# Five stages of a perceiver block: shared semaphore clears, load groups, query units ahead of their batch, and ReLU experts inside gated attention

## What was changed

- The clear of semaphores is dealt out to all five engines, and takes several stages' semaphores at once.
- Cross attention: one load semaphore becomes three (keys, queries, rest), with the loads reordered; the fill of the key stack is divided between VectorE and ScalarE; waits stand where their data is first used.
- Gated attention and the ReLU experts become one stage: the first expert tile's norm, turn and logits are made in the course of the last attention tile, the experts' PSUM banks are those of gated attention, their weights and rows are loaded during it, and the bias row is split into three bfloat16 parts and added by one matmul per pair. Weights of grouped attention use buffers of gated attention and are loaded from ScalarE's queue behind its last tile.
- Grouped attention: squares and rotations of the next batch's two query units are made at the end of a batch; one copy of values is moved; at the start the norm and the six angle steps are interleaved, with a semaphore of their own for the frequencies.
- Rotary attention: one load semaphore becomes three, with the loads reordered.

```diff
     def dma(self, name, per=1, credit=0):
         return self.sig(name, per, 16, credit)
 
-    def clear(self):
-
+    def clear(self, *others):
+
+        signals = [signal for space in (self, *others) for signal in space.signals]
         with self.nc.Block() as block:
             @block.gpsimd
             def _(g):
-                for signal in self.signals:
+                for signal in signals[0::5]:
                     g.sem_clear(signal.sem)
+
+            @block.sync
+            def _(sp):
+                for signal in signals[1::5]:
...
+            @block.tensor
+            def _(pe):
+                for signal in signals[4::5]:
+                    pe.sem_clear(signal.sem)
 
...
+        def fill_stack(copy, eng, parity_of_head, done):
+
+            eng.wait_ge(pair_row_set.sem, pair_row_set.at(0, 3))
+            for kind, lo, n in ((IMG_VER, 0, IMG), (TXT_VER, IMG, TXT)):
+                copy(k_stack[PEAK_ROWS, parity_of_head:H:2, lo:lo + n],
+                     pair_row[:, kind, :].unsqueeze(2).broadcast_to([16, PAIRS, n])).then_inc(done.sem, 1)
...
+                    sp.dma_start(bk[:, kind, :], A[f"L0_xattn_b_k{suffix}"]).then_inc(keys_loaded.sem, 16)
+                    sp.dma_start(gk[:, kind, :], A[f"L0_xattn_g_k{suffix}"]).then_inc(keys_loaded.sem, 16)
                 sp.dma_start(len_int[:, :], lens_in[0].broadcast_to([P, 1])).then_inc(len_loaded.sem, 16)
-
+                sp.dma_start(wq[:, :, :], A["L0_xattn_w_q"].rearrange("(c p) n -> p c n", p=P)).then_inc(queries_loaded.sem, 16)
+                sp.dma_start(bq[:, :], A["L0_xattn_b_q"]).then_inc(queries_loaded.sem, 16)
+                sp.dma_start(gq[:, :], A["L0_xattn_g_q"].broadcast_to([SEQ, DIM])).then_inc(queries_loaded.sem, 16)
+                for kind, suffix in enumerate(("_img", "")):
+                    sp.dma_start(wv[:, kind, :, :], A[f"L0_xattn_w_v{suffix}"].rearrange("(c p) n -> p c n", p=P)).then_inc(rest_loaded.sem, 16)
+                    sp.dma_start(bv[:, kind, :], A[f"L0_xattn_b_v{suffix}"]).then_inc(rest_loaded.sem, 16)
+                sp.dma_start(wo[:, :, :], A["L0_xattn_w_o"]).then_inc(rest_loaded.sem, 16)
+                sp.dma_start(bo[:, :], A["L0_xattn_b_o"]).then_inc(rest_loaded.sem, 16)
+                sp.dma_start(residual[:, :], x_in[0]).then_inc(residual_loaded.sem, 16)
...
             def _(a):
                 a.preload_act_table_set("natural_log_exp_and_others")
+                fill_stack(a.copy, a, 1, stack_set_odd)
                 a.wait_ge(N.eps_set.sem, N.eps_set.at(0))
                 a.wait_ge(eps_set.sem, eps_set.at(0))
-                a.wait_ge(loaded.sem, loaded.at(0, LOADS))
+                a.wait_ge(keys_loaded.sem, keys_loaded.at(0, 6))
...
                 head_parts = q_parts[:, :, :, :].rearrange("q c r e -> q c e r")
-                pe.wait_ge(loaded.sem, loaded.at(0, LOADS))
-                pe.wait_ge(v_setup.sem, v_setup.at(0, 4))
-                pe.wait_ge(stack_set.sem, stack_set.at(0, 4))
-                pe.wait_ge(ones_set.sem, ones_set.at(0, 3))
+                pe.wait_ge(keys_loaded.sem, keys_loaded.at(0, 6))
...
                     if j == 4:
+                        if isinstance(b, int):
+                            pe.wait_ge(v_setup.sem, v_setup.at(0, 3))
+                            pe.wait_ge(ones_set.sem, ones_set.at(0, 3))
+                            pe.wait_ge(stack_set_even.sem, stack_set_even.at(0, 2))
+                            pe.wait_ge(stack_set_odd.sem, stack_set_odd.at(0, 2))
+                            pe.wait_ge(rest_loaded.sem, rest_loaded.at(0, 6))
                         pe.wait_ge(qn_done.sem, qn_done.at(b))
...
-                v.wait_ge(loaded.sem, loaded.at(0, LOADS))
+                fill_stack(v.tensor_copy, v, 0, stack_set_even)
                 v.wait_ge(position_set.sem, position_set.at(0, 2))
-                v.wait_ge(ones_set.sem, ones_set.at(0, 3))
-
                 v.tensor_reduce(slot[:, :], K.ident[:, :].rearrange("p (d e) -> p e d", e=8), AX.X, ALU.add).then_inc(v_setup.sem, 1)
+                v.tensor_copy(ident_low[:, :], K.ident[0:SEQ, 0:SEQ]).then_inc(v_setup.sem, 1)
+                v.wait_ge(keys_loaded.sem, keys_loaded.at(0, 6))
+                v.wait_ge(queries_loaded.sem, queries_loaded.at(0, 3))
                 v.tensor_scalar(gq[:, :], gq[:, :], float(D) ** -0.5, None, ALU.mult).then_inc(v_setup.sem, 1)
-                v.tensor_tensor(bv_sum[:, :], bv[:, 0, :], bv[:, 1, :], ALU.add).then_inc(v_setup.sem, 1)
-                v.tensor_copy(ident_low[:, :], K.ident[0:SEQ, 0:SEQ]).then_inc(v_setup.sem, 1)
-                v.wait_ge(v_setup.sem, v_setup.at(0, 4))
+                v.wait_ge(v_setup.sem, v_setup.at(0, 3))
...
                 make_keys(0, 0)
+                v.wait_ge(rest_loaded.sem, rest_loaded.at(0, 6))
+                v.tensor_tensor(bv_sum[:, :], bv[:, 0, :], bv[:, 1, :], ALU.add).then_inc(v_setup.sem, 1)
+                v.wait_ge(v_setup.sem, v_setup.at(0, 4))
+                v.wait_ge(ones_set.sem, ones_set.at(0, 3))
                 trial(0, None)
...
+        flat = early.wqk[:, :, :].rearrange("p c n -> p (c n)")
+        self.wq = flat[:, 0:CH * H * D].rearrange("p (c n) -> p c n", c=CH)
+        self.wk = flat[:, CH * H * D:CH * (H + KV) * D].rearrange("p (c n) -> p c n", c=CH)
+        self.wv = early.wv
...
@@ -1131,11 +1170,11 @@
                     sp.dma_start(pos[:, CTX:ALL], A["draft_pos"][b].broadcast_to([P, SEQ])).then_inc(pos_loaded.sem, 16)
 
                 load_positions(0)
-                sp.dma_start(residual[:, :], x_in[0]).then_inc(residual_loaded.sem, 16)
-                sp.dma_start(inv_freq[:, :], A["gqa_inv_freq"]).then_inc(loaded.sem, 16)
+                sp.dma_start(inv_freq[:, :], A["gqa_inv_freq"]).then_inc(inv_freq_loaded.sem, 16)
                 sp.dma_start(sign[:, :], A["gqa_sign"]).then_inc(loaded.sem, 16)
                 sp.dma_start(norm_w[:, 0:1], A["L1_xattn_k_norm_w"]).then_inc(loaded.sem, 16)
                 sp.dma_start(norm_w[:, 1:2], A["L1_xattn_q_norm_w"]).then_inc(loaded.sem, 16)
+                sp.dma_start(residual[:, :], x_in[0]).then_inc(residual_loaded.sem, 16)
...
-                a.wait_ge(consts_set.sem, consts_set.at(0, 4))
+                def squares(b, u):
+                    a.wait_ge(unit_done.sem, unit_done.at(b, u + 1))
+                    if Q_UNITS <= u < Q_UNITS + 2:
+                        a.wait_ge(ss_done.sem, ss_done.at(b, u - Q_UNITS + 1))
+                    if u >= Q_UNITS + KV:
+                        a.wait_ge(ss_done.sem, ss_done.at(b, Q_UNITS + (u - Q_UNITS) // KV))
+                    a.activation(square_of(u), big_ps[:, u % 3, 0:unit_views(u)[0]], ACT.Square).then_inc(square_done.sem, 1)
+
+                N.scalar(a, 0)
+                a.wait_ge(consts_set.sem, consts_set.at(0, 3))
                 a.wait_ge(loaded.sem, loaded.at(0, LOADS))
...
+                for u in range(Q_UNITS):
+                    squares(0, u)
                 with a.Fori(0, BATCH) as b:
...
+                    for u in range(Q_UNITS, UNITS):
+                        squares(b, u)
...
                             low_copy(Q_UNITS + KV + u - 16)
+                    copy_values(3)
...
+                    for u in range(Q_UNITS):
+                        squares(b + 1, u)
                     a.wait_ge(out_done.sem, out_done.at(b))
...
-                v.wait_ge(loaded.sem, loaded.at(0, LOADS))
+                v.memset(inv[:, :], 0.0).then_inc(consts_set.sem, 1)
+                N.statistics(v, 0)
+                v.wait_ge(inv_freq_loaded.sem, inv_freq_loaded.at(0))
+                angle_step(0, 1)
+                N.normalise(v, 0)
+                angle_step(0, 2)
+                tail_rows(0)
+                for k in range(3, 7):
+                    angle_step(0, k)
                 v.wait_ge(ones_set.sem, ones_set.at(0, 2))
                 v.wait_ge(blocks_set.sem, blocks_set.at(0, 2))
-
...
-                v.memset(inv[:, :], 0.0).then_inc(consts_set.sem, 1)
                 v.wait_ge(consts_set.sem, consts_set.at(0, 4))
-                N.statistics(v, 0)
-                N.normalise(v, 0)
-                tail_rows(0)
-                for k in range(1, 7):
-                    angle_step(0, k)
                 v.wait_ge(table_done.sem, table_done.at(0, 3))
                 for k in range(1, 7):
                     angle_step(1, k)
+                def rotate(b, u):
...
+                    last.then_inc(by_sin_done.sem, 1)
+                for u in range(Q_UNITS):
+                    rotate(0, u)
                 with v.Fori(0, BATCH) as b:
...
+                    for u in range(Q_UNITS, UNITS):
+                        rotate(b, u)
...
+                    for u in range(Q_UNITS):
+                        rotate(b + 1, u)
                     v.wait_ge(out_done.sem, out_done.at(b))
...
-        wo = S.sb("wo", [P, H, DIM])
+        wo = ahead.wo
...
```

(155 more changed lines are left out.)

310 lines of the change are left out of this document (134 added, 176 removed).

## What the kernel has to compute

```python
x = x + cross_attention(layernorm(x), ctx, lens)      # 16 heads of 16, image and text keys apart
x = x + gated_attention(layernorm(x))                 # 16 heads of 128, 4 key heads, causal, rotary, sigmoid gate
x = x + relu_experts(layernorm(x))                    # 8 experts, the 2 best by gate logits, their mean
x = x + grouped_attention(layernorm(x), ctx, pos)     # 16 heads of 128, 4 key heads, rms norm, rotary, 1665 keys
x = x + rotary_attention(layernorm(x))                # 16 heads of 16, causal, rotary scaled by the row's norm
x = x + gelu_experts(layernorm(x))                    # 8 experts, top 2, and a shared one

def relu_experts(x, gate_w, gate_b, expert_w, expert_b):
    gate_logits = jnp.einsum('nsd,de->nse', x, gate_w) + gate_b
    _, top_idx = jax.lax.top_k(gate_logits, 2)
    all_out = jax.nn.relu(jnp.einsum('nsd,edo->nseo', x, expert_w) + expert_b)
    sel = jnp.take_along_axis(all_out, top_idx[..., None], axis=2)
    return sel.mean(axis=2)
```

## The kernel as it stood

| what | value |
|---|---|
| median of 3 runs | 2177.95 us (2161.49 to 2179.23) |
| the profiled execution | 2172.14 us, its span 2170.4 us |
| TensorE busy with matmuls | 1825.8 us, 84% of the span |
| VectorE, ScalarE, GpSimd busy | 1277.3, 895.0 and 562.2 us |
| last store of cross attention issued, first load of gated attention | 593.36, 600.88 us |
| last store of gated attention issued, first load of the ReLU experts | 803.62, 810.02 us |
| reduction over the experts, first and last of four tiles | 847.0, 894.6 us |
| last store of the ReLU experts issued, first load of grouped attention | 898.88, 903.16 us |
| y of grouped attention, first and last of eight batches | 1067.5, 1998.9 us |
| last store of grouped attention issued, first load of rotary attention | 1999.32, 2006.22 us |
| last row sum of the GELU experts | 2160.57 us |

### One profiled run, no edit

One profiled execution on the slowest core, in us unless ns is written; L12 is line 12 of the kernel. 1 busy time (PEld: TensorE's weight loads), 2 busy tenths in 40 slices (PEclk: granted clock), 3 DMA queues, 4 the chain that ended last, 5 costly groups with the idle time before them and its releaser, 6 DMA issues. The chain is left out here.

```text
span 2170.4 us, 38297 instructions
## 1 busy us (share of the span) xinstructions
PE 1825.8 (84%) x14008; PEld 1208.0 (56%) x14016; DVE 1277.3 (59%) x2463; ACT 895.0 (41%) x1488; POOL 562.2 (26%) x548
## 2 busy tenths in 40 slices
PE   4887897889548857689999999999999999998466
PEld 2454554555436642347749477493865848567244
DVE  7466554665146742486574764748657486662574
ACT  3444663556323422245252542525325263351123
POOL 6133321333023330051150602406024060420110
PEclk9999999999778986789999998999989999997578
DMA  3676366754520004121020200202012020100200
GB/s 124 160 187 150 111 138 163 177 139 115 128 90 9 6 16 172 50 64 47 20 67 27 83 30 29 71 13 83 30 35 78 5 78 30 53 29 3 63 16 25
DMA packets 92034, 158.00 MB, mean 73 GB/s; under 512 B 12167, under 2 KB 83221, under 8 KB 91157
## 3 DMA queue, kind: packets, MB, share of 16 engines
q1 hardware_dynamic: 58550, 103.66, 14.6%
q10 hardware_dynamic: 33376, 52.79, 11.1%
HBM read 133.39 MB, written 23.04 MB: 72 GB/s over the span
## 5 line engine op out<-in xcount | busy, mean ns | idle before, releaser
L1557 DVE TENSOR_TENSOR gqa_work<-gqa_big_ps,gqa_work 128x512 f32<-128x512 f32 x224 | 152.4, 689 | 135.0 <-PE gqa_big_ps L1423 118.8
L1436 PEld LDWEIGHTS gqa_pv_ps<-gqa_v,gqa_work 128*128 128x128 f32 (+1 forms) x1792 | 215.1, 191 | 9.0 <-issue 3.5
L1436 PE MATMUL gqa_pv_ps<-gqa_v,gqa_work 128*128 128x129 f32 (+1 forms) x1792 | 218.0, 275 | 0.0
L1423 PE MATMUL gqa_big_ps<-gqa_q,gqa_k 128*128 128x256 f32 (+1 forms) x896 | 213.0, 381 | 0.0
L1324 ACT ACTIVATE gqa_work<-gqa_work 128x1024 f32<-128x1024 f32 x112 | 118.4, 1057 | 227.3 <-DVE gqa_work L1557 227.3
L1387 PE MATMUL gqa_pv_ps<-gqa_weights_wv,gqa_weights_ctxT 128*128 128x512 f32 x416 | 207.7, 624 | 0.0
L1359 PE MATMUL gqa_big_ps<-gqa_weights_ctxT,gqa_weights_wk 128*128 128x416 f32 (+1 forms) x512 | 195.9, 525 | 7.6 <-DVE gqa_by_sin L1534 7.6
L1534 DVE SCALAR_TENSOR_TENSOR gqa_by_sin<-gqa_big_ps,gqa_norm_w,gqa_sin 64x416 f32<-64x416 f32 (+2 forms) x288 | 190.5, 662 | 6.7
L1193 POOL TENSOR_TENSOR gqa_q<-gqa_q,gqa_by_sin 128x512 f32<-128x512 f32 x16 | 20.3, 1272 | 622.1 <-DVE gqa_by_sin L1534 622.1
L1423 PEld LDWEIGHTS gqa_big_ps<-gqa_q,gqa_k 128*128 128x128 f32 (+1 forms) x896 | 155.2, 183 | 32.1 <-DVE gqa_work L1557 6.9
L1540 DVE TENSOR_REDUCE gqa_peaks<-gqa_big_ps 128x1 f32<-128x416 f32 (+1 forms) x256 | 134.1, 583 | 45.9 <-PE gqa_big_ps L1409 45.9
(11 more groups left out here) (414 smaller groups left out, 3272.7 us busy)
## 6 DMA issues: line engine op xcount, KB each, us to landing
cross_k_stack<-cross_k_spread ACTq DMA_DIRECT2D x32, 672.0 KB, 14.1
gqa_work<-gqa_rstd_rows SPq DMA_DIRECT2D x24, 832.0 KB, 4.9
cross_k_stack<-cross_k_spread ACTq DMA_DIRECT2D x32, 528.8 KB, 9.8
gqa_weights_ctxT<-in_ctxT SPq DMA_DIRECT2D x7, 1601.0 KB, 6.7
cross_k_spread<-cross_k_parts SPq DMA_DIRECT2D x24, 448.0 KB, 6.5
cross_k_spread<-cross_k_parts SPq DMA_DIRECT2D x24, 352.5 KB, 2.9
gqa_pos<-in_pos SPq DMA_DIRECT2D x10, 800.5 KB, 4.1
gqa_work<-gqa_rstd_rows SPq DMA_DIRECT2D x8, 834.0 KB, 4.2
```

The lines of the kernel that those rows point to most:

```text
L1423: mm = pe.matmul(bank[:, g % 2 * 256:g % 2 * 256 + 256], k_sb[:, g, lo:lo + n], q_sb[:, 4 * g:4 * g + 4, :], start=(g % 2 == 0), stop=(g % ...
L1436: mm = pe.matmul(pv_ps[:, i // 3, i % 3 * 129:i % 3 * 129 + 129], prob[0:n, j % SLOTS, i, :], v_sb[0:n, j, i // 2, :], start=(j == 0 and i ...
L1557: v.tensor_tensor(prob[0:n, j % SLOTS, 4 * half:4 * half + 4, :].rearrange("p i k -> p (i k)"), big_ps[0:n, 2 * (j % 2) + half, :], peak_r ...
```

## Forecast, written ahead of the run

Nothing was taken to set the pace for long between gated attention's last store and grouped attention's first load. Savings of 46 + 22 + 5 + 6 + 5 + 12 = 96 us from 2178 gave 2082 us, between 2055 and 2112.

## Measured

Run time went down by 3.4%.

| | before | after |
|---|---|---|
| median | 2173.52 us (2161.49 to 2179.23, 4 runs) | 2098.61 us (2095.00 to 2100.95, 4 runs) |
| span of the profiled execution | 2170.4 us | 2099.2 us |

The ratio is 0.9661, with a 95% interval of 0.9613 to 0.9709: 75 us are gone, where 96 were forecast. Its lines add up to the difference of the spans.

The account below looks back on a forecast made before the run.

Parts of the forecast that it names:

- The merge: From gated attention's last store to grouped attention's first load: first expert tile prepared earlier, bfloat16 bias; 54 us, 46 saved.
- The query units: At grouped attention's seven batch boundaries, rotations move under the output's matmuls; some 3.2 us were exposed, 22 us saved.
- The clock, the rival: In grouped attention, closing gaps could lower the granted clock from 0.95 to about 0.83, giving 2206 us; slower: chance 0.02.
- The start of cross attention: At the kernel's start, half the stack fill on ScalarE and first keys waiting for fewer loads save 6 us.
- The clears: Between stages, some 4 us of semaphore clearing is divided by five; three such places save 12 us.
- The two other starts: Grouped attention's angles no longer wait behind all small loads, saving 5 us; rotary attention's first group arrives 5 us earlier.

## Review

### Why the prediction was right on the whole, and where its steps were off

The forecast was 2082 us (2055 to 2112) and the kernel took 2098.6. It is faster, as forecast; of 96 us 75 came. **The main cause of the gain is the merge of gated attention and the ReLU experts.** It took 48.4 us out of the stretch between the last store of gated attention and the first load of grouped attention (99.54 to 51.17), and put some 2 of them back into gated attention. With the two stages apart again (the old bias addition and separate weight buffers with them) and all else as changed, that stretch was 102.53 us and the kernel 2143.06 us, a ratio to the kernel before of 0.9913 where the whole change has 0.9661.

**The merge, 46 us forecast, 48.4 measured.** The forecast added the stretch up tile by tile, and these terms hold one by one. From the last store of gated attention it is 12.9 us to the first tile's reduced sum (15 forecast), then 12.0, 13.6 and 7.7 for the tiles (13, 13, 8), then 5.0 for store and clear (5). Against the kernel before, 34.1 of the 48.4 us lie on the way to the first reduced sum (12.9 from 47.0: the drained start, the loads and the first tile), and 14.3 in the three further tiles (33.3 from 47.6). What the bfloat16 bias alone brought was not separated. The loop is what the forecast said it would be: the last experts' Relu on ScalarE, the reduction of 3.65 us on VectorE, the next norm and turn.

The forecast put at nothing what the moved work costs where it now stands: the first expert tile's norm, turn and logits are inside the last tile of gated attention, on the same engines. Gated attention went from 202.7 to 207.5 us. Its third and last tile, in the kernel before:

```profile
741.10:780.95 39.85, 33.03 (x308) 24.61 (x308) 29.03 (x84) 18.62 (x32) 16.45 (x15) 1.00 0.03 8
780.95:803.62 22.67, 15.56 (x200) 13.39 (x200) 7.34 (x13) 2.43 (x4) 4.39 (x5) 0.78 0.04 12
```

And after:

```profile
742.03:784.24 42.21, 35.38 (x308) 26.59 (x308) 29.14 (x84) 18.61 (x32) 16.47 (x15) 0.94 0.04 11
784.24:809.21 24.97, 18.76 (x210) 17.11 (x211) 10.35 (x27) 3.21 (x8) 4.44 (x5) 0.73 0.49 191
```

Half of the 4.8 us is not the merge's. The third tile runs the same instructions and lost 2.4 us at a clock of 0.94 in place of 1.00; with the two stages apart it took 42.4 us too. The last tile took in the moved work and lost 2.3 us, at 0.73 in place of 0.78. In a run with the merge in which this tile had 0.78 it took 23.2 us, 0.6 more than before. So the moved work costs 0.6 us there at the same clock, and the clock made it 2.3.

**The query units, 22 us forecast, 5.9 measured: the step that failed.** The forecast counted 3.2 us as exposed at each of seven batch boundaries, and read it from VectorE. The rotations of the two query units stood between the projection of the output and the first key unit's rotation there, 5.2 us after y. But a wait of VectorE counts only where the engine that sets the pace waits too. TensorE did not, but for a moment. This is the boundary behind a batch in the kernel before, in the timeline of TensorE:

```profile
1198.60 1.12 PE L1375 MATMUL gqa_big_ps<-gqa_square,const_ones 128*128 128x512 f32 x2 [1.10 <-ACT gqa_square L1250]
1199.56 1.56 PE L1359 MATMUL gqa_big_ps<-gqa_weights_ctxT,gqa_weights_wk 128*128 128x417 f32 x4
1200.96 1.88 PE L1387 MATMUL gqa_pv_ps<-gqa_weights_wv,gqa_weights_ctxT 128*128 128x512 f32 x4
1202.68 1.02 PE L1375 MATMUL gqa_pv_ps<-gqa_square,const_ones 128*128 128x512 f32 x2
```

It idles 1.10 us for the squares of the query units, and then goes straight on with keys and values while VectorE rotates. That 1.1 us is all that could be had: 7 × 1.1 = 7.7 us. TensorE's idle time in the seven batches fell by 5.4 us (36.3 to 30.9), its busy time by 0.5, and the sum is the 5.9 us. With the two units back at the head of their batch and all else as changed the idle time was 36.0 us again.

**The clock, the rival, did not strike, but it outweighs the term.** The forecast feared 0.83 in grouped attention where 0.95 had been. It was 0.96 in the seven batches before and after. That the two means agree is luck, as the clock falls in other places. Before, three batches end in a long spell of half clock and one in a short one, and all seven have a dip some 40 us behind their start; they take 129.1 to 138.4 us. After, that dip is gone, six of the seven batches end in a spell and take 133.1 us, and one has none and takes 126.6. The end of the full-clock batch and of the next one in the kernel after, in the timeline of TensorE (query unit, query unit, output projection, squares; ahead of the second one the last of the weighted values):

```profile
1130.39 3.79 PE L1392 MATMUL gqa_big_ps<-gqa_xnT,gated_weights_wqk 128*128 128x64 f32 x32
1134.89 3.68 PE L1392 MATMUL gqa_big_ps<-gqa_xnT,gated_weights_wqk 128*128 128x64 f32 x32
1138.51 3.67 PE L1515 MATMUL gqa_misc_ps<-gqa_weights_wo,gqa_work 128*64 128x256 f32 x32
1142.11 1.12 PE L1418 MATMUL gqa_big_ps<-gqa_square,const_ones 128*128 128x512 f32 x2
...
1251.26 5.82 PE L1479 MATMUL gqa_pv_ps<-gqa_v,gqa_work 128*128 128x129 f32 x48
1257.01 4.85 PE L1392 MATMUL gqa_big_ps<-gqa_xnT,gated_weights_wqk 128*128 128x64 f32 x32
1263.36 6.93 PE L1392 MATMUL gqa_big_ps<-gqa_xnT,gated_weights_wqk 128*128 128x64 f32 x32
1270.22 5.10 PE L1515 MATMUL gqa_misc_ps<-gqa_weights_wo,gqa_work 128*64 128x256 f32 x32
1275.25 1.12 PE L1418 MATMUL gqa_big_ps<-gqa_square,const_ones 128*128 128x512 f32 x2
```

And two windows of 2.5 us of the second one, at its first query unit's start and ahead of its second:

```profile
1256.58:1259.08 2.50, 2.50 (x24) 2.38 (x22) 1.93 (x10) 0.00 (x0) 0.00 (x0) 1.00 0.00 0
...
1261.58:1264.08 2.50, 2.50 (x14) 2.50 (x14) 0.00 (x0) 1.06 (x2) 0.00 (x0) 0.50 0.00 0
```

From the start of the first query unit to the first key matmul behind the squares (at 1143.08 and at 1276.21) the same instructions take 12.7 us where the clock is 1.00, and 19.2 us where it is 0.50 for most of the way: 6.5 us per batch, the whole difference of 133.14 and 126.62. TensorE shows as busy in both windows; what it did before the clock fell is 48 matmuls of weighted values and the first 2.5 us of the first of the two narrow query units. The Trainium skill (TensorE: Matmul & The Clock Gate, What's actually happening) says that the gate has two states, 1.2 and 2.4 GHz; the trace agrees, with windows at 0.50 and at 1.00 and others only where the clock changes.

When the query projection was made by matmuls of 512 columns instead, eight records per unit in place of 32 (its queries are other numbers then), the long spells went, the clock was 0.99 and the seven batches took 869.2 us instead of 925.3. Of these 56 us some 19 are shorter work (a unit takes 1.94 us in place of 3.68, and a batch at full clock 123.9 in place of 126.6), and the rest is the spells. What the run shows is on what the length of a spell hangs. The fall itself is not explained by narrow matmuls: in two of the seven wide batches the clock still fell in the first query unit and came back some 3 us later, and with wide matmuls and late units it did so in all seven. What makes it fall stays open.

The two places of the query units were compared with the wide projection as well. With late units the kernel took 2050.2 us (ratio 0.9452) and its seven batches 883.6, with early units 2037.5 (0.9436) and 869.2; they ran on two chips and the intervals of the ratios overlap, so the batches must decide. One early batch with another batch behind it has the same clock as all late ones, 0.97, with falls in the same two places. The early one took 125.04 us and TensorE idled 3.4 of them, a late one 126.24 and 4.5. So at the same clock early units are worth 1.1 to 1.2 us per boundary, which is the wait of 1.1 us in the kernel before. The other 0.8 us of the 2.0 per batch are the clock's. With the narrow projection the clock went the other way: late units had 10.6 us less busy time. So what early units bring beyond this wait is the clock's, in either direction, and no row of the kernel before would have told it.

**The start of cross attention, 6 us forecast, none seen.** The fill is divided as meant (8.03 us on VectorE, 10.95 beside it on ScalarE, from 18.27) and TensorE's first keys start at 14.29 us where they started at 22.31; what they waited for last is a small load of gains, where the forecast named the context's. But this lead melts within the first batch: the first query projection is 5.9 us earlier, the first scaled key 2.7, the first y 0.4 (137.8 from 138.2). The step from 5.9 to 2.7 is in the rows: the query projection, its bias and the keys behind it take 8.2 us where they took 5.0, at a recorded clock of 1.00 both times, and why is open. At the stage's end it is 3.9 us behind. That last number is not the change's: with the same code for this stage the last store was issued at 588.1 to 597.3 us in seven profiles (596.4 and 590.1 on one chip), against 593.4 in the one profile of before, and the first y at 131.3 to 137.8 against 138.2. So a gain of up to 7 us stands at the first y in some of them, and may hide in the spread at the end. The stage's old start alone was not run, and what it is worth stays open.

**The clears, 12 us forecast, 10.3 measured.** The joint to gated attention fell by 3.1, that to rotary attention by 2.5, the end by 4.7 us. With GpSimd alone clearing, these places and the one ahead of grouped attention gave back 3.4, 2.7, 4.6 and 4.3 us, and the kernel took 2112.5 us (ratio 0.9773). The mechanism is right. The sum was not: it took some 4 us of clearing at each of three places, divided them by five and then counted all of the 12 us, where its own numbers leave 0.8 us at each place and give 9.6.

**The two other starts.** Grouped attention's start gained 8.5 us against 5 forecast (156.4 from 164.9). With this code, or nearly this, it took 153.9 to 160.6 us in seven profiles, so its gain is 4 to 11 us, and what moves it within that was not isolated. Rotary attention with the GELU experts gained 6.8 against 5: its first turned input stands 7.6 us behind the first load, from 13.4.

So the forecast gain of 96 us was 25 above the profiled difference of 71.2: 16 from the query units, 10 from the start of cross attention, 5 from the longer gated attention and 2 from the clears, less the 8 by which the merge and the two other starts brought more. The merge carried the forecast; that misses of 32 us, with 8 the other way, left the time inside a range of some 30 us is in part luck.

### What to carry to other kernels

Before a wait of a side engine goes into a sum, look at what the engine that sets the pace does in the same microseconds: here VectorE was late by several microseconds and TensorE idled for 1.1. Joining two small stages with drained ends pays (48 us of 2170), but count what the moved work costs the stage that takes it in (here 2.3 us in its last tile, most of it the clock). Before an idle time or a batch time is compared between two kernels, compare where their clocks fall, and set batches with the same falls side by side. Where a stage alternates between 1.00 and 0.50 of the clock, look at what the matrix engine does around the fall: the same amount of query projection in wide matmuls took 56 us off seven batches, some 37 of them by shorter spells, though that run left its heads in another layout, so that the rest of a kernel would have to be fitted to it.

### What the runs showed of the hardware that was not expected

- TensorE's clock fell to half in the midst of work: the rows show TensorE busy 2.50 of 2.50 us ahead of the fall and through it. It fell in the first query unit's matmuls of 64 columns, at the same place of the batch, in six of seven batches of the changed kernel in both of its profiles. With matmuls of 512 columns and late units it fell in the first query unit too, in all seven batches, but was back after some 3 us, where the narrow ones had it at half for some 14.
- A matmul of 64 columns is no cheap one. Each of the 32 records of a query unit brings its own load of 128 columns of weights, and the unit takes 3.68 us, 115 ns per record, at full clock, and 6.93 us, 217 ns, in the spell. The Trainium skill (TensorE: Matmul & The Clock Gate, LDWEIGHTS (loading the stationary operand)) gives the load as its columns divided by 1.2, in ns, which makes an estimate of 107 ns for 128. The pace of 115 ns per record at full clock is near it, and the 217 ns at half clock are twice as much; the record of a single load lasts 192 ns on the mean at full clock, more than the pace, so the loads overlap.
- The fill of 16 partitions in bfloat16 took 10.95 us on ScalarE for the half that VectorE did in 8.03.
- Identical code for cross attention's stage ended anywhere from 588.1 to 597.3 us, while the six batches of grouped attention that had the spell came out at 133.0 to 133.2 us.
